# Feed-forward pass of a graph network: the residual sum made by an accumulating gather instead of VectorE

**Profiler page.** The page is one execution under the profiler, slowest core; times in us unless marked ns, Lnnn a source line. Parts: engine busy times, 40 slices in busy tenths (PEclk is TensorE's granted clock), DMA queues, the critical chain, the costliest instruction groups (busy, mean ns, idle before and its releaser), DMA issues. The chain is left out here.

```text
span 5780.9 us, 74953 instructions
## 1 busy us (share of the span) xinstructions
PE 4155.4 (72%) x16190; PEld 2483.5 (43%) x16190; DVE 3894.8 (67%) x13424; ACT 2814.9 (49%) x6338; POOL 3460.5 (60%) x3064
## 2 busy tenths in 40 slices
PE   5666659999995655466664679977897779856643
PEld 2233335555552333354443445534443434446543
DVE  6576669999996444377775786557665787746633
ACT  0344438788782110166664445534443565546643
POOL 4676758888876888645556660046203767755455
PEclk8787779999997777777886999989998899978866
DMA  7233323333333444556664775457545666657621
GB/s 224 68 86 80 82 69 109 114 111 110 111 97 75 62 62 62 76 181 187 193 188 153 187 212 146 131 167 217 164 142 153 198 191 202 195 179 230 201 76 60
DMA packets 785238, 802.36 MB, mean 139 GB/s; under 512 B 138080, under 2 KB 551848, under 8 KB 784666
## 3 DMA queue, kind: packets, MB, share of 16 engines
q1 hardware_dynamic: 428922, 393.84, 24.0%
q0 software_dynamic: 117504, 209.42, 15.4%
q10 hardware_dynamic: 238368, 194.32, 10.0%
HBM read 445.32 MB, written 351.92 MB: 138 GB/s over the span
## 5 line engine op out<-in xcount | busy, mean ns | idle before, releaser
L540 PE MATMUL gate_bank<-gate_ht,gate_whh 128*128 128x512 f32 x1764 | 878.6, 619 | 36.0 <-issue 22.9
L1023 POOL DMA_INDIRECT xh<-mean_xh,node_pos x392 | 376.9, 961 | 341.7 <-DVE mean_xh L1079 201.1
L540 PEld LDWEIGHTS gate_bank<-gate_ht,gate_whh 128*128 128x128 f32 x1764 | 338.0, 201 | 424.7 <-issue 387.9
L2217 PE MATMUL back_ps_sums<-back_same,back_rows 128*128 128x512 f32 x400 | 288.9, 889 | 284.9 <-DMA back_rows<-x_a,back_idx 283.9
L1631 POOL DMA_INDIRECT ffn_rows<-att_sums,up_idx x392 | 394.3, 1006 | 109.0 <-issue 108.2
L355 POOL DMA_INDIRECT gate_rows<-h_a,by_pos x200 | 196.9, 984 | 433.4 <-POOLq L118 326.5
L536 PE MATMUL gate_bank<-by_rank,gate_win 128*128 128x512 f32 x882 | 442.4, 602 | 6.1 <-ACT gate_z L671 6.1
L1675 PE MATMUL ffn_ps_f<-ffn_hg,up_f 128*128 128x512 f32 x784 | 387.7, 597 | 2.2 <-ACT ffn_hg L1833 2.2
L1668 PE MATMUL ffn_ps_u<-ffn_xs_t,up_up_w 128*128 128x512 f32 x784 | 386.6, 595 | 1.1 <-ACT ffn_xs_t L1861 1.1
L671 ACT ACTIVATE gate_z<-gate_bank,gate_b_rz 128x512 f32<-128x512 f32 x294 | 201.1, 684 | 354.4 <-PE gate_bank L540 235.7
L2198 POOL DMA_INDIRECT back<-back_out,back_dest x200 | 324.8, 1624 | 68.1 <-issue 60.1
(11 more groups left out here) (270 smaller groups left out, 11623.1 us busy)
## 6 DMA issues: line engine op xcount, KB each, us to landing
mean_x<-x_a SPq DMA_DIRECT2D x196, 256.0 KB
back<-blank ACTq DMA_DIRECT2D x99, 264.0 KB, 4.6
mean_rows<-back SPq DMA_DIRECT2D x98, 264.0 KB
hp<-mean_xh SPq DMA_DIRECT2D x98, 264.0 KB
gate_x<-xh SPq DMA_DIRECT2D x98, 264.0 KB
gate_hot<-hot_rows SPq DMA_DIRECT2D x100, 256.0 KB
ffn_x<-in_x_in SPq DMA_DIRECT2D x98, 256.0 KB
ffn_xr<-in_x_in SPq DMA_DIRECT2D x98, 256.0 KB
```

What stands on the lines that cost most here:

```text
L540: last = nc.tensor.matmul(bank_[:, :], whh[:, c * D:(c + 1) * D], ht[:, t.slot4, :], start=not inputs, stop=True)
L1023: nc.gpsimd.indirect_dma_start(out=g["xh"][:, :], out_offset=bass.IndirectOffsetOnAxis(ap=pos_all[:, t.n, j:j + 1], axis=0), in_=xh[:, t.n ...
L2217: last = nc.tensor.matmul(ps_sums[t.slot][:, :], rows[:, t.slot4, j, :], same[:, t.slot, j, :], start=j == 0, stop=j == J - 1)
```

**Timings so far.**

- time, median of 3: 5774.84 us (5774.69 to 5782.55)
- profiled execution: time, span: 5782.73 us, 5780.9 us
- granted TensorE clock, mean of the span: 0.865
- busy in the whole span: PE, DVE, ACT, POOL: 72%, 67%, 49%, 60%
- feed-forward pass: first gather starts, last sum `a` starts: 778.4 us, 1698.5 us
- in 1000 to 1100 us: PE, DVE, ACT, POOL busy, clock: 98.19, 97.56, 79.29, 86.88 us, 1.00

**Computes.**

```python
out = jax.ops.segment_sum(wv, dst, num_segments=N)
out = out.reshape(N, HID) @ oW + ob
x = layer_norm(x + out, ln1_g, ln1_b)
h = x @ f1W + f1b
h = jax.nn.gelu(layer_norm(h, lnf_g, lnf_b), approximate=False)
h = h @ f2W + f2b
x = layer_norm(x + h, ln2_g, ln2_b)
return x
...
x = _layernorm(x + _L0_gnn_ref(x, edge_index, edge_attr_32, ...), axis=-1)
```

**Modification.**

`rows`, `x` and the old `a` (four places each) give way to one `a` of six places. SP loads `x` straight into a place of `a`. GpSimd's gathers then wait for that load and write into the same place with `compute_op=ALU.add`, so the DMA adds the attention row to what lies there. VectorE's addition and its semaphore `a_done` go away; the statistics wait for the gathers themselves. The load of `x` for a tile now waits until `xh` of the tile six back is made.

```diff
-        rows, x = f.sb("rows", [P, 4, J, D]), f.sb("x", [P, 4, J, D])
-        a, xh = f.sb("a", [P, 4, J, D]), f.sb("xh", [P, 4, J, D])
+        a, xh = f.sb("a", [P, 6, J, D]), f.sb("xh", [P, 4, J, D])
...
-        x_loaded, gathered = (f.sems(s, 4) for s in ("x_loaded", "gathered"))
+        x_loaded, gathered = (f.sems(s, 6) for s in ("x_loaded", "gathered"))
...
                 if t := tile_at(0):
-                    wait_alone(sp, a_done, t.n - 3)
-                    sp.dma_start(flat(x[:, t.slot4, :, :]), nm_tile(g["x_in"], t)).then_inc(x_loaded[t.slot4], 16)
+                    wait_alone(sp, xh_done, t.n - 5)
+                    sp.dma_start(flat(a[:, t.n % 6, :, :]), nm_tile(g["x_in"], t)).then_inc(x_loaded[t.n % 6], 16)
...
             def gather(t):
-                wait(pool, a_done, t.n - 3)
+                wait(pool, x_loaded[t.n % 6], 16 * (t.n // 6 + 1))
                 pool.nop(nofuse=True)
                 for j in range(J):
                     nc.gpsimd.indirect_dma_start(
-                        out=rows[:, t.slot4, j, :], out_offset=None, in_=g["att_sums"][:, :],
-                        in_offset=bass.IndirectOffsetOnAxis(ap=idx[:, t.n, j:j + 1], axis=0)
-                    ).then_inc(gathered[t.slot4], 16)
+                        out=a[:, t.n % 6, j, :], out_offset=None, in_=g["att_sums"][:, :],
+                        in_offset=bass.IndirectOffsetOnAxis(ap=idx[:, t.n, j:j + 1], axis=0), compute_op=ALU.add
+                    ).then_inc(gathered[t.n % 6], 16)
...
-                            xh[:, t.slot4, j, :], a[:, t.slot4, j, :], mv[:, root_slot(t, LN1), LN1, j, 0:1],
+                            xh[:, t.slot4, j, :], a[:, t.n % 6, j, :], mv[:, root_slot(t, LN1), LN1, j, 0:1],
...
-                if t := tile_at(2):
-                    wait(dve, gathered[t.slot4], 64 * (t.u4 + 1))
-                    wait(dve, x_loaded[t.slot4], 16 * (t.u4 + 1))
-                    wait(dve, xh_done, t.n - 3)
-                    nc.vector.tensor_tensor(flat(a[:, t.slot4, :, :]), flat(rows[:, t.slot4, :, :]),
-                                            flat(x[:, t.slot4, :, :]), ALU.add).then_inc(a_done, 1)
                 if t := tile_at(3):
-                    wait(dve, a_done, t.n + 1)
-                    statistics(t, LN1, stats1, [a[:, t.slot4, j, :] for j in range(J)])
+                    wait(dve, gathered[t.n % 6], 64 * (t.n // 6 + 1))
+                    statistics(t, LN1, stats1, [a[:, t.n % 6, j, :] for j in range(J)])
```

More of the change, by code:

```diff
@@ L1577, in ffn_pass @@
         ps_f, ps_t, ps_q, ps_s, ps_y = (f.ps(s) for s in ("ps_f", "ps_t", "ps_q", "ps_s", "ps_y"))
-        x_loaded, gathered = (f.sems(s, 4) for s in ("x_loaded", "gathered"))
+        x_loaded, gathered = (f.sems(s, 6) for s in ("x_loaded", "gathered"))
         xr_loaded, stored = f.sems("xr_loaded"), f.sems("stored")
         constants_set = f.sem("constants_set")
-        (a_done, xh_done, xh_turned, xa_t_done, x1t_done, q_made, prod_done, xs_done, xs_turned, xs_t_done, up_made,
+        (xh_done, xh_turned, xa_t_done, x1t_done, q_made, prod_done, xs_done, xs_turned, xs_t_done, up_made,
          gelu_done, f2_made, y2t_done, y2_turned, u_done, xb_done, z_done, shift_done, y_done, vars_done,
          roots_done) = (
-            f.sem(s) for s in ("a_done", "xh_done", "xh_turned", "xa_t_done", "x1t_done", "q_made", "prod_done",
+            f.sem(s) for s in ("xh_done", "xh_turned", "xa_t_done", "x1t_done", "q_made", "prod_done",
                                "xs_done", "xs_turned", "xs_t_done", "up_made", "gelu_done", "f2_made", "y2t_done",
```

**Predicted.** It took three engines as nearly full, with GpSimd setting the pace once accumulation fell on it. Terms: 5775 + 247 (accumulation) + 35 (wait for x) = about 6057 us; predicted 6055 us, range 5920 to 6110.

**After the run.** New time over old: 1.0593, so slower.

The changed kernel takes 6122.48 us (median, 6113.64 to 6141.41), the kernel before 5779.18 us beside it: ratio 1.0593, 95% interval 1.0574 to 1.0613, so 343 us slower. The profiled execution has a span of 6115.6 us at a mean granted clock of 0.851.

What follows compares the result with a forecast made beforehand.

Steps and rivals of the forecast that it cites:

- its direction: Whole kernel: slower, with a chance of 0.91, against 0.06 faster and 0.03 within 0.2%.
- its first mechanism: Feed-forward pass: accumulating gathers hold GpSimd longer, 0.63 us more each, 2.5 us a step, 247 us.
- What bounds the pass: Steady feed-forward pass: TensorE, VectorE and GpSimd nearly full at about 9.4 us a step; GpSimd then sets the pace.
- The accumulation's price: GpSimd's gathers: 0.63 us more each, from later scatters' 1.626 against 0.996; 2.5 us a step, 98 times, 247 us.
- The wait for x: Gathers wait for SP's load of x, which the root almost hides: 0.3 to 0.6 us a step, 30 to 50 us.
- the predicted 0.45 us: Feed-forward step before the change: DMA engines busy until about 1213.1 us, while gathers start at 1212.65.
- The relief of VectorE: Feed-forward pass: 0.683 us a step off VectorE, alone bringing about 10 to 15 us in all.

**Why the prediction was wrong in its size, and right in its direction and its first mechanism.**

**The cause.** The change made GpSimd's step longer, in a pass where GpSimd then sets the pace, by two things that add up. Accumulating gathers hold GpSimd longer: with SP's load of x moved a step earlier, so that nobody waits for it, the kernel took 5949.86 us with accumulation and 5725.02 without, 225 us. And the gathers now wait for x: without accumulation, the kernel took 5843.28 us with the load where the change puts it and 5725.02 with it a step earlier, 118 us. These kernels ran on another chip, where the kernel before took 5724.76 us: the two costs are 3.9% and 2.1% of that. Together they are 343 us or 6.0%, and the measured loss is 343 us or 5.9% (6122.48 against 5779.18 us). The wait costs the same with accumulation: the changed kernel's ratio to the kernel before is 1.0593, and 1.0391 with the load moved alone, 2.0 points less.

**What bounds the pass** was read as three nearly full engines, of which GpSimd would set the pace once its work grew. It did: both costs lie on GpSimd, and both showed in the time. TensorE and VectorE fitted into the longer step, as predicted: TensorE was busy for 76 to 82 of each 100 us from 1000 to 2000 us and its granted clock there was 0.88 to 0.93, where it had been 98 of 100 at 1.00.

**The accumulation's price** was predicted as 247 us, from another pass whose accumulating scatters hold GpSimd for 1.626 us beside gathers of 0.996. That a scatter's price into HBM would hold for a gather into SBUF was an inference; it did: 1.593 against 1.006 us. Four times 0.587 us and 98 steps make 230 us, and the runs show 225. This step was right, if 17 to 22 us high.

**The wait for x is the step that failed.** It was predicted as 0.3 to 0.6 us a step, 30 to 50 us in all, and cost 118 us; in the steady pass it is 1.62 us a step, where 0.19 stood before. (98 steps of the difference would be 140 us, but the first twelve tiles, gathered while the pipeline fills, hardly wait: up to 900 us the gathers' idle time is 1.51 us a tile, of which 0.90 are the gaps.) The order was seen rightly: SP issues x behind `xr`, the second load of x, which waits for GpSimd's sum `xb`, so that only the root of 2.9 us can hide it. The term was sized by the moment at which the DMA engines went quiet in the kernel before, 0.45 us after its gathers began. But the gathers begin later than the traffic ends. In one step of the changed kernel the two loads' last packets moved near 1204.5 us (this is the DMA row over 1200.5 to 1206.5 us, 0.15 us a digit):

```profile
DMA  9203697211009568399999996100000000000000
```

and the gather began at 1206.20, 1.7 us later. In the next step the traffic ended near 1218.05 and the gather began at 1219.14, 1.1 us later. With the smaller of these added, the predicted 0.45 us would have been 1.55. Over the 30 steps from 1000 to 1400 us the gathers started between 3.53 and 6.26 us after SP began to issue x, 4.02 on average, and in 27 of them the profile names the load of x as what they waited for. Even the shortest wait is then 1.15 us, since GpSimd is free 2.4 us after that issue. With the load issued a step earlier the wait was gone. A lag behind the last byte is also what stands in the Trainium skill, "DMA: Bandwidth & Descriptors", section "Anatomy of one DMA — SWDGE (gpsimd) path": it puts a fixed cost of some 2.0 us on a DMA, most of it after the last byte, before the semaphore is raised. The section is on DMAs that GpSimd issues, while this load is SP's; its 1.1 and 1.7 us from the last packet to the gather are what the trace shows.

The long cases go together with a store: among the 30 steps, the six in which SP issued x within 0.4 us of ScalarE's store of y took 4.58 to 6.26 us from the issue to the gather; most of the others took 3.5 to 3.8. In the kernel without accumulation it is the same: 11 of 36 steps had the store that near and took 4.31 to 5.23 us, and of the other 25 all but three took 3.5 to 4.0. That the two DMAs share the DMA engines then is only a reading of it; no run moved the store alone.

**The relief of VectorE** was said to bring 10 to 15 us alone at the most, and was left out of the sum. It brought nothing: with both costs taken away the ratio to the kernel before is 1.0001 (0.9989 to 1.0012), which leaves room for a gain of 6 us at the most. The step stayed at 9.4 us. VectorE only came 0.6 us earlier to an instruction (`var`, 0.332 to 0.864 us) that ends as GpSimd's `xb` ends, and TensorE was busy for 99% of the time from 1000 to 1600 us. Whether GpSimd or TensorE holds the step at 9.4 us was not separated.

**The range** (5920 to 6110 us) ended too low because of this one term, the wait for x: with the wait at its 118 us instead of 35 the sum is 6140 us, and the measured time is 6122; the rest is mostly the accumulation, put 22 us too high.

**What to carry to other kernels.**

An accumulating indirect DMA takes an addition from VectorE and holds GpSimd longer (here 0.683 us less on VectorE for 2.35 us more on GpSimd, a step); ask which of the two is the fuller engine before the trade, and price it from any accumulating DMA that the kernel already has. If the DMA adds onto loaded data, the load gets a consumer that is steps earlier than the old one: look at what stands ahead of the load in its queue, and count from its issue to the start of what waits for it, not to the last packet. Here one number in SP's order (the other load one tile later) gave back a third of the loss; the rest, 225 us, is the time for which the accumulating gathers hold GpSimd.

**What the runs showed of the hardware.**

- Accumulation costs GpSimd 0.6 to 0.7 us for an indirect DMA of 128 rows, whichever way it goes: 1.593 against 1.006 us for gathers into SBUF, 1.626 for scatters into HBM, against 0.961 and 0.969 for the plain scatters of two other passes. A gather of 64 KB also makes 112 packets more in the DMA queue, with the same bytes.
- A VectorE `tensor_tensor` that reads two SBUF operands, running beside an accumulating gather, went with a gather of 2.16 us instead of 1.55, 0.6 us a step. The kernel before with accumulating gathers (onto rows set to zero at the start) and nothing else changed, so with the addition kept and no wait for x, took 6003.30 us; the changed kernel with SP's load of x a step earlier, so without the addition and also without the wait, took 5949.86. So the addition's removal is worth 53 us once the gathers accumulate, and nothing when they don't. The two kernels differ in their tile places too. That the addition is the cause is read from the timeline (33 of 33 such gathers from 1000 to 1400 us took 2.15 to 2.18 us) and not shown by a run that moves it alone.
- VectorE's small `tensor_scalar` (`var`) stood until GpSimd's `tensor_tensor` (`xb`) ended. The Trainium skill, "SBUF — State Buffer", section "SBUF: two separate sides", says that a GpSimd instruction and a VectorE instruction in a 2-port mode take a shared pair of ports exclusively: the one that starts first has it for its whole instruction, and the other waits. The trace agrees: in the kernel with VectorE's addition removed, plain gathers and no wait for x, `var` ended 0.05 us after `xb`, at 0.864 us on average instead of 0.332, while in the changed kernel, where it did not run beside `xb`, it took 0.239.
